# The gated cell of a message layer as three products of rounded parts, its gate weights streamed in order of use

### What is the reference?

```python
m = jax.nn.relu(m_in @ W1.T + b1) @ W2.T + b2
agg = jax.ops.segment_sum(m, dst, num_segments=h.shape[0])
gi = agg @ W_ih.T + b_ih          # W_ih, W_hh: 1536 x 512
gh = h @ W_hh.T + b_hh
i_r, i_z, i_n = jnp.split(gi, 3, axis=1)
h_r, h_z, h_n = jnp.split(gh, 3, axis=1)
r = jax.nn.sigmoid(i_r + h_r)
z = jax.nn.sigmoid(i_z + h_z)
n = jnp.tanh(i_n + r * h_n)
h_new = (1.0 - z) * n + z * h
bn = gamma * (h_new - run_mean) * jax.lax.rsqrt(run_var + BN_EPS) + beta
return h + bn
```

### What was edited?

`cell` is cut in two. `cell_inputs` keeps the product with `W2` and the aggregate (now `c.agg`) and is a block of its own. The new `cell` is the block after it, with the gates alone. Every operand of the gates becomes a high and a low part: `nh`, `nl` from `nT`, `ah`, `al` from the aggregate, `wh`, `wl` from the weights. Each float32 matmul becomes three of float32r. The inner order changes: before, the spans were outside and the terms inside; now the terms are outside, then the three products, then the spans.

The weights are no longer loaded whole. The host lays them out by gate, and SP loads one gate at a time, 256 KB for each of its one or two sources, into one of two slots (`RAW` = 2). The loads for gates 0 and 1 are issued in `cell_inputs`; the load for gate g waits until the low part of gate g-2 is written. The rounded weights have two slots as well, so the high part of gate g waits for the matmuls of gate g-2. `high(n)` stands in ScalarE's list and `low(n)` in VectorE's, between the steps of the gates before. In `GATES` the sources of gates 1 and 3 are in the order h, aggregate. The tiles `tt` and the second half of `zz` are gone: `rr` and one `zz` serve instead, with waits for their readers, and `xT` plus `nT` comes before the step with `zz`.

```diff
-def cell(c, d, w2, s_w2):
+def cell_inputs(c, d, w2, s_w2):
...
-                sp.dma_start(whh[:, :, :], d["whh"]).then_inc(s_whh, 16)
-                sp.dma_start(wih[:, :, :], d["wih"]).then_inc(s_wih, 16)
+                for n in range(RAW):
+                    gate_load(c, sp, d, n)
...
-                        for a, w in SPANS:
-                            for t, (lhs, rhs) in enumerate(terms):
-                                mm = pe.matmul(c.psf[:, at + a:at + a + w], lhs, rhs[:, a:a + w],
-                                               start=(t == 0), stop=(t == len(terms) - 1))
-                        mm.then_inc(s_mm, 1)
...
+RAW = 2
+GATES = [(m, g, of) for m in range(KD) for g, of in ((2, "h"), (0, "hi"), (2, "i"), (1, "hi"))]
+def gate_load(c, sp, d, n):
+    m, g, of = GATES[n]
+    for i, f in enumerate(of):
+        sp.dma_start(c.raw[:, n % RAW, i * KD:i * KD + KD, :], d["whh" if f == "h" else "wih"][:, g * KD + m, :, :])\
+            .then_inc(c.s_raw[n % RAW], 16)
+def cell(c, d):
+    nc = c.nc
+    with ExitStack() as ctx:
+        sb = lambda name, shape, dt: ctx.enter_context(nc.sbuf_tensor(name, shape, dt))
+        wh, wl = (sb("cw" + n, [P, 2, 2 * KD, P], F32R) for n in "hl")
+        nn = sb("nn", [P, 2, N], F32)
+        rr = sb("rr", [P, N], F32)
+        zz = sb("zz", [P, N], F32)
+        nh, nl, ah, al = (sb(n, [P, KD, N], F32R) for n in ("nhi", "nlo", "ahi", "alo"))
...
+        LAST = len(GATES)
+        loaded = lambda n: 16 * sum(len(GATES[i][2]) for i in range(n % RAW, n + 1, RAW))
+        with nc.Block() as block:
+            @block.sync
+            def _(sp):
+                for n in range(RAW, LAST):
+                    sp.wait_ge(s_wl, n - RAW + 1)
+                    gate_load(c, sp, d, n)
+            @block.tensor
+            def _(pe):
+                for n, (m, g, of) in enumerate(GATES):
+                    j = n % 4
+                    if j == 0 and m >= 1:
+                        pe.wait_ge(s_n, m)
+                    elif n >= 2:
+                        pe.wait_ge(s_free, 3 * m + j - 1)
+                    pe.wait_ge(s_wl, n + 1)
+                    at, last = n % 2 * 1536, len(of) * KD - 1
+                    for i, f in enumerate(of):
+                        high, low = (nh, nl) if f == "h" else (ah, al)
+                        for k in range(KD):
+                            if n == 0:
+                                pe.wait_ge(s_nl, k + 1)
+                            if n == 1 and f == "i":
+                                pe.wait_ge(s_al, k + 1)
+                            t = i * KD + k
+                            for p, (w, x) in enumerate(((wh, high), (wh, low), (wl, high))):
+                                for a, size in SPANS:
+                                    mm = pe.matmul(c.psf[:, at + a:at + a + size], w[:, n % 2, t, :],
+                                                   x[:, k, a:a + size], start=(t == 0 and p == 0),
+                                                   stop=(t == last and p == 2))
+                    mm.then_inc(s_mm, 1)
+            @block.scalar
+            def _(act):
+                def high(n):
+                    if n >= LAST:
+                        return
+                    size = len(GATES[n][2]) * KD
+                    act.wait_ge(c.s_raw[n % RAW], loaded(n))
+                    if n >= 2:
+                        act.wait_ge(s_mm, n - 1)
+                    act.activation(wh[:, n % 2, 0:size, :], c.raw[:, n % RAW, 0:size, :], ACT.Copy).then_inc(s_wh, 1)
+                high(0)
+                for k in range(KD):
+                    act.activation(nh[:, k, :], c.nT[:, k, :], ACT.Copy).then_inc(s_nh, 1)
+                high(1)
+                for k in range(KD):
+                    act.activation(ah[:, k, :], c.agg[:, k, :], ACT.Copy).then_inc(s_ah, 1)
                 for m in range(KD):
-                    n = KD + 4 * m
+                    n = 4 * m
+                    act.wait_ge(s_mm, n + 1)
+                    if m >= 2:
+                        act.wait_ge(s_x, m - 1)
+                    act.activation(nn[:, m % 2, :], tile_sum(c, 0), ACT.Identity, bias=c.p("bhh", 8 + m))\
+                        .then_inc(s_free, 1)
+                    high(n + 2)
+                    act.wait_ge(s_mm, n + 2)
+                    if m >= 1:
+                        act.wait_ge(s_t, m)
+                    act.activation(rr[:, :], tile_sum(c, 3), ACT.Sigmoid, bias=c.bs[:, m:m + 1]).then_inc(s_free, 1)
+                    high(n + 3)
+                    high(n + 4)
+                    act.wait_ge(s_n, m + 1)
+                    act.activation(nn[:, m % 2, :], nn[:, m % 2, :], ACT.Tanh).then_inc(s_tn, 1)
+                    act.wait_ge(s_mm, n + 4)
+                    if m >= 1:
+                        act.wait_ge(s_x, m)
+                    act.activation(zz[:, :], tile_sum(c, 3), ACT.Sigmoid, bias=c.bs[:, 4 + m:5 + m])\
+                        .then_inc(s_free, 1)
+                    high(n + 5)
+                    act.wait_ge(s_t, m + 1)
+                    act.activation(zz[:, :], zz[:, :], ACT.Identity, scale=c.sc[:, m:m + 1],
+                                   bias=c.sh[:, m:m + 1]).then_inc(s_u, 1)
+            @block.vector
+            def _(dve):
+                done = [0]
+                def then(ins):
+                    done[0] += 1
+                    ins.then_inc(s_step, 1)
+                    dve.wait_ge(s_step, done[0])
+                def low(n):
+                    if n >= LAST:
+                        return
+                    size = len(GATES[n][2]) * KD
+                    dve.wait_ge(s_wh, n + 1)
+                    dve.tensor_tensor(wl[:, n % 2, 0:size, :], c.raw[:, n % RAW, 0:size, :],
+                                      wh[:, n % 2, 0:size, :].bitcast(F32), ALU.subtract).then_inc(s_wl, 1)
+                low(0)
+                for k in range(KD):
+                    dve.wait_ge(s_nh, k + 1)
+                    dve.tensor_tensor(nl[:, k, :], c.nT[:, k, :], nh[:, k, :].bitcast(F32), ALU.subtract)\
+                        .then_inc(s_nl, 1)
+                low(1)
+                for k in range(KD):
+                    dve.wait_ge(s_ah, k + 1)
+                    dve.tensor_tensor(al[:, k, :], c.agg[:, k, :], ah[:, k, :].bitcast(F32), ALU.subtract)\
+                        .then_inc(s_al, 1)
+                for m in range(KD):
+                    n = 4 * m
                     v = nn[:, m % 2, :]
+                    low(n + 2)
                     dve.wait_ge(s_free, 3 * m + 2)
                     dve.tensor_tensor(v, v, rr[:, :], ALU.mult).then_inc(s_r, 1)
+                    low(n + 3)
                     dve.wait_ge(s_r, m + 1)
                     dve.wait_ge(s_mm, n + 3)
                     dve.scalar_tensor_tensor(v, tile_sum(c, 0), c.p("bih", 8 + m), v, ALU.add, ALU.add)\
                         .then_inc(s_n, 1)
+                    low(n + 4)
                     dve.wait_ge(s_tn, m + 1)
-                    then(dve.tensor_tensor(tt[:, :], c.nT[:, m, :], v, ALU.subtract))
+                    then(dve.tensor_tensor(rr[:, :], c.nT[:, m, :], v, ALU.subtract))
+                    then(dve.tensor_tensor(c.xT[:, m, :], c.xT[:, m, :], c.nT[:, m, :], ALU.add))
                     dve.wait_ge(s_free, 3 * m + 3)
-                    then(dve.tensor_tensor(tt[:, :], tt[:, :], zz[:, m % 2, :], ALU.mult))
-                    dve.tensor_tensor(zz[:, m % 2, :], tt[:, :], v, ALU.add).then_inc(s_t, 1)
-                    then(dve.tensor_tensor(c.xT[:, m, :], c.xT[:, m, :], c.nT[:, m, :], ALU.add))
+                    then(dve.tensor_tensor(rr[:, :], rr[:, :], zz[:, :], ALU.mult))
+                    dve.tensor_tensor(zz[:, :], rr[:, :], v, ALU.add).then_inc(s_t, 1)
+                    low(n + 5)
                     dve.wait_ge(s_u, m + 1)
-                    dve.tensor_tensor(c.xT[:, m, :], c.xT[:, m, :], zz[:, m % 2, :], ALU.add).then_inc(s_x, 1)
+                    dve.tensor_tensor(c.xT[:, m, :], c.xT[:, m, :], zz[:, :], ALU.add).then_inc(s_x, 1)
...
+    with ExitStack() as keep:
+        kp = lambda name, shape: keep.enter_context(c.nc.sbuf_tensor(name, shape, F32))
+        c.agg = kp("agg", [P, KD, N])
+        c.raw = kp("wraw", [P, RAW, 2 * KD, P])
+        c.bs, c.sc, c.sh = kp("bs", [P, 8]), kp("sc", [P, KD]), kp("sh", [P, KD])
+        with ExitStack() as ctx:
+            c.ST = ctx.enter_context(c.nc.sbuf_tensor("ST", [P, KD, N + W], F32))
+            w2, s_w2 = c.ahead(ctx, "w2", [P, KD, D], d["w2"])
+            edge_network(c, d)
+            cell_inputs(c, d, w2, s_w2)
...
-    a["wih"] = tile(v["L1_gnn_W_ih"].T)
-    a["whh"] = tile(v["L1_gnn_W_hh"].T)
+    gates = lambda w: np.ascontiguousarray(tile(w.T).reshape(P, KD, G3 // P, P).transpose(0, 2, 1, 3))
+    a["wih"], a["whh"] = gates(v["L1_gnn_W_ih"]), gates(v["L1_gnn_W_hh"])
```

(24 more changed lines are left out.)

40 lines of the change are left out of this document (8 added, 32 removed).

### What did one profiled run look like?

How to read it: one execution, slowest core, us unless ns; L and a number is a source line. 1 busy time by engine, 2 the same in 40 slices (tenths; PEclk the granted TensorE clock), 3 DMA queues, 4 the chain that set the end, 5 groups by cost and what they waited for, 6 DMA issues and landing times. The chain is left out here.

```text
span 2375.2 us, 36495 instructions
## 1 busy us (share of the span) xinstructions
PE 2020.1 (85%) x10667; PEld 1501.1 (63%) x10667; DVE 1337.3 (56%) x1905; ACT 1096.9 (46%) x1732; POOL 681.5 (29%) x470
## 2 busy tenths in 40 slices
PE   5776799778949999999967679999999984899998
PEld 2455444255537777777756438999755544898997
DVE  6584377434226666766630425555411228999996
ACT  2462466121026666766630107777301115776674
POOL 3000200000764534544437127778200004000000
PEclk8897899877979999999989899999999998999999
DMA  2200780113037877877736238888400011000001
GB/s 89 78 1 1 202 276 11 38 58 124 2 92 251 282 242 254 294 269 267 270 116 170 86 96 202 205 202 205 167 0 1 0 79 81 1 1 1 0 0 44
DMA packets 118430, 282.55 MB, mean 119 GB/s; under 512 B 51264, under 2 KB 58426, under 8 KB 108542
## 3 DMA queue, kind: packets, MB, share of 16 engines
q1 hardware_dynamic: 50478, 189.25, 23.8%
q0 software_dynamic: 67792, 91.34, 13.7%
HBM read 242.05 MB, written 53.89 MB: 125 GB/s over the span
## 5 line engine op out<-in xcount | busy, mean ns | idle before, releaser
L1951 PE MATMUL ps<-ft,kw 128*128 128x125 f32 x2880 | 343.1, 279 | 37.0 <-DVE ft L1876 23.8
L1951 PEld LDWEIGHTS ps<-ft,kw 128*128 128x128 f32 x2880 | 331.1, 193 | 51.1 <-DVE ft L1876 30.7
L1122 POOL DMA_INDIRECT xg<-nrows,idx x128 | 245.0, 1914 | 264.7 <-PE ps L1148 232.5
L1445 POOL DMA_INDIRECT pg<-prows,srcI x170 | 214.3, 1261 | 55.3 <-issue 39.5
L1476 PEld LDWEIGHTS ps<-ehot,msg 125*128 125x128 f32 x1360 | 159.7, 193 | 11.6 <-issue 5.7
L1210 ACT ACTIVATE wh<-wexp 128x2048 fp32r<-128x2048 f32 x64 | 122.8, 1920 | 95.7 <-DVE gates L1266 62.2
L1476 PE MATMUL ps<-ehot,msg 125*128 125x125 f32 x1360 | 160.6, 277 | 6.6 <-ACT ehot L1568 5.4
L1900 ACT ACTIVATE ksq<-ksrc,kn 128x750 f32<-128x750 f32 (+2 forms) x144 | 116.5, 813 | 97.7 <-DVE cube L1859 97.7
L1820 POOL COPY ksrc<-nT 128x500 f32<-128x500 f32 (+1 forms) x10 | 10.8, 1075 | 520.9 <-SPq L1811 281.1
L1161 PE MATMUL ps<-wh,xh 128*128 128x512 f32 x364 | 151.0, 415 | 6.6 <-DVE xl L1285 6.6
L1272 DVE TENSOR_TENSOR wgl<-wexp,wh 128x2048 fp32r<-128x2048 f32 x64 | 146.6, 2291 | 2.2 <-ACT wh L1210 2.0
(11 more groups left out here) (276 smaller groups left out, 4072.3 us busy)
## 6 DMA issues: line engine op xcount, KB each, us to landing
wexp<-wexp_d SPq DMA_DIRECT2D x64, 1024.0 KB, 6.2
wexp<-wexp_d SPq DMA_DIRECT2D x64, 512.0 KB, 6.3
yrows<-y SPq DMA_DIRECT2D x91, 256.0 KB, 5.8
yrows<-nought POOLq DMA_DIRECT2D x1, 16384.0 KB, 57.1
attr<-attr_d SPq DMA_DIRECT2D x42, 250.0 KB, 5.5
kw<-kw_d SPq DMA_DIRECT2D x2, 4608.0 KB, 19.0
qs<-qk SPq DMA_DIRECT2D x32, 156.2 KB, 7.0
ks<-qk SPq DMA_DIRECT2D x32, 156.2 KB, 7.1
```

Source lines behind the costliest of these rows:

```text
L1122: pool.indirect_dma_start(xg[:, e % 2, h, :], None, d["nrows"], bass.IndirectOffsetOnAxis(ap=idx[:, 2 * e + h:2 * e + h + 1], axis=0), bou ...
L1445: pool.indirect_dma_start(pg[:, p % 4, t % 2, :], None, d["prows"], bass.IndirectOffsetOnAxis(ap=c.srcI[:, t:t + 1], axis=0)).then_inc(s_g ...
L1951: mm = pe.matmul(out[:, m * B:m * B + B], w[:, k, f, m * P:m * P + P], ft[:, f % RF, a:a + B], start=False, stop=False, skip_group_check=True)
```

### How long did it take before?

| | us |
|---|---|
| median of three runs | 2389.14 (2387.55 to 2391.43) |
| the profiled execution | 2376.94 |
| its span, first to last instruction | 2375.2 |
| TensorE busy | 2020.1 |
| VectorE busy | 1337.3 |
| ScalarE busy | 1096.9 |

### What was predicted before the run?

Matmul time alone was taken to bound the gates. Products with drain 163.8 + start 3.6 + clock 1.7 - 201.7 = -32.6 us, taken off the median 2389.1: 2356.5, range 2346 to 2367.

### Faster or slower?

New time over old: 0.9881, so faster.

The changed kernel took 2360.48 us (median of four runs, 2359.49 to 2363.13), the kernel before, run beside it, 2388.35 (2386.92 to 2391.43). The ratio is 0.9881, 95% interval 0.9866 to 0.9896: 27.9 us less, where 32.6 were forecast. The forecast of 2356.5 was 4.0 too low, inside the range of 2346 to 2367: 4.7 from the difference, less 0.8 by which the kernel before now has a lower median than the three runs that the forecast started from.

What follows compares the result with a forecast made beforehand.

Steps and rivals of the forecast that it cites:

- Products: Gates: 864 one-pass matmuls, 0.229 us for 512 columns and 0.110 for 226, sum 163.6 us plus 0.2 drain, against 201.7.
- Start: Before the first gate matmul: block border, high weights, high and low nT after the aggregate add 3.6 us.
- Clock at the start: First gate terms: TensorE idles 5.3 us, then 3.30 us at half clock; 1.7 us lost, between nothing and twice that.
- Rounding in steady state: Gates: weight rounding on ScalarE and VectorE costs nothing, covered by the next gate; tightest chain 6.0 us against 6.8.
- the three places named: Low weights of gates 5, 9 and 13, where the rounding chain had only 0.8 us to spare.
- Loads and tail: Gate-by-gate weight loads put nothing on the path; the tail after the last gate stays 7.4 us.
- The difference taken over to the median: Whole kernel: the 32.6 us saved on the profiled execution taken unchanged off the timed median 2389.1, giving 2356.5.
- wait of the rounding chain: Rival 1, gates: links a half longer make three tight places wait 2.2 us each, 6.6 us, 2363; chance 0.10.
- F32 price: Rival 4, gates: rounded matmuls cost as much as F32, +100 us; chance within the 0.02 shared with half gains.
- pace of 0.215: Rival 2, gates: rounded matmuls at bare pass time, 0.215 and 0.095 us, 12.4 less, 2344; chance 0.07.
- clock below 1.00 later than 4 us into the stage: Sign of being wrong, gates: stretches of clock below 1.00 after the first 4 us would point to rival 3.
- rival 3: Gates: recurring waits drop TensorE from full clock at seven places; at 4 us waits 40 us, 2396; chance 0.03.

Runs made afterwards that it cites:

- a smaller cover: The changed kernel without the third product (low weights times high operand), roundings, loads and waits kept: one run, 2317.82 us, gates 117.26 us.
- the second profile of before: The kernel before, unchanged, profiled in another execution: 2392.53 us, 15.6 above the first profiled execution; edge network 302.9 us against 284.6.

### Why was the prediction right, point by point?

- **The bound.** Right: matmul time and nothing else, before and after.
- **Products, 163.6 us.** This term is the one mis-sized most: it measured 166.2, 2.6 more. The 0.229 taken for 512 columns was 0.236; the 0.110 for 226 was 0.105. The two rows it came from gave 0.228 and 0.2325, and the value was put at the lower because there all 128 rows are used, as here; the gates lie above both, and just above the 0.234 that was kept as the upper end. For 226 columns the argument was that the weight load, 0.116 apart in the earlier trace rows, sets the pace; in the triples they follow after 0.105, so it does not hold them to that. The Trainium skill (TensorE: Matmul & The Clock Gate, Back-to-back issue gap) gives 216 ns for 512 columns. The trace differs: no gate stage here has a median below 0.231 us.
- **Start, 3.6 us.** 3.55 measured, by the chain as forecast: border, high weights, high nT, low nT.
- **Clock at the start, 1.7 us.** The mechanism was right, the size too small: 2.95 in one profile, 2.3 in the other, within the range of nothing to 3.4. The stretch that it rested on the earlier trace rows had 2.96 us of work at half clock after 4.87 us of idle time (its first 0.34 us were still idle); here, after 5.26, it was 5.89 and 4.65. Over the seven profiles with that idle time the loss is 1.7 to 2.95, so the forecast stands at the least that was seen. The Trainium skill (TensorE: Matmul & The Clock Gate, The HAM clock gate) says that how many matmuls run slow at a kernel's start varies from run to run; here, ahead of a later stage, two profiles of one program differ in the same way, 5.89 and 4.65 us.
- **Rounding in steady state, nothing.** Right, with more to spare than thought: 1.24 us instead of 0.8, as the chain that was worked out at 6.0 us measured 5.7 and its cover 6.9 instead of 6.8. With a smaller cover the waits came at the three places named.
- **Loads and tail, nothing.** Right: 7.63 us against 7.69, and no load is named as a releaser.
- **The difference taken over to the median.** Right: 29.0 us by the stage in the profiles, 27.9 by the timed runs. That the forecast did not start from the profiled execution was needed: its 12 us below the median lie in the edge network, as the second profile of before shows, and the changed kernel's profiled execution (2363.13) lies 2.65 above its median.

Sum by measured terms: 3.55 - 32.5 - 0.1 = -29.0, against -32.6; the 3.6 between them are the 2.6 of the pace and the 1.25 of the clock, less 0.2 for start, tail and rounding. So it was no luck of errors that cancel: both miss to the same side. Of the rivals none came. There was no wait of the rounding chain, no F32 price, and no pace of 0.215: that three matmuls in a row share their weights, which spoke for it, saved nothing, since each has a weight load of its own (PEld and PE both x10955) and the order that shares less, with the spans outside, takes the same 0.576. One sign that the prediction gave for being wrong did show by its letter: clock below 1.00 later than 4 us into the stage. It lasted to 5.9 us. But it is the half clock of the start, longer than forecast, and not rival 3, which needed waits inside the gates; there are none. The stage of about 164 us that the prediction named beside it left its own clock term out; it took 169.17.

### What carries over to other kernels?

Three rounded products beat one float32 product of two records if TensorE is the bound and the rounding engines have time: here a term went from 2.10 to 3 x 0.577 = 1.73 us. Price the matmul at the slower of the paces that the same kernel shows (even that, 0.2325, was short of the 0.236 here), and a start after an idle time with the half clock that follows (5.26 us of it were followed by 3.4 to 5.9 us). Where operands have to be prepared ahead of a stage, prepare them beside the stage before, and let TensorE run on from one into the other without a block border: that was worth 7.7 us here, a quarter of what the whole change brought.

### What did the runs show of the hardware?

- An idle time of 2.02 us ahead of the gates was followed by half clock (1.3 us into them). One of 1.70 us in the kernel before, in both of its profiles, was not, nor were three of 1.1 us, nor one of 2.40 us in its edge network. So the length of the idle time alone does not tell; what else it takes isn't settled.
- After the same idle time of 5.26 us, in seven profiles, 3.41 to 5.89 us of the next stage ran at half clock.
- Rounded matmuls of 512, 256 and 226 columns, one after the other, start 0.232 to 0.236, 0.119 and 0.105 to 0.111 us apart; with the spans outside, the 226 cost 6 ns more and two of 512 together 6 to 7 less, and the sum stays.
- One program's edge network took 284.6 us in one execution and 302.9 in another, with the gates equal to 0.02 us. With the same code it took 311.1 to 312.7 in four profiles on one chip and 300.6 to 302.9 in six others.
